# Low halves of the transposed tokens moved from GpSimd to VectorE, with new orders of work

## The edit

GpSimd keeps the powers and the last normalizations; `transposed_lo` becomes a `tensor_sub` of VectorE. VectorE and ScalarE get new orders in the loop and the wind-down, and TensorE in the wind-down. The parts left out reorder the same calls.

```diff
 # GpSimd
-            def transposed_lo(g, parity, c):
-
-                pool.wait_ge(xt_hi_done, C * g + c + 1)
-                nc.gpsimd.tensor_tensor(xt_lo[parity][:, c, :], xt_raw[parity][:, c, :], xt_hi[parity][:, c, :],
-                                        ALU.subtract).then_inc(xt_lo_done, 1)
-
-            for c in range(C):
-                transposed_lo(0, 0, c)
             def body(i, parity, finish=True, close=True):
-                if close:
-                    inverse_deviations(i - 2)
-                transposed_lo(i + 1, 1 - parity, 0)
-                transposed_lo(i + 1, 1 - parity, 1)
-                transposed_lo(i + 1, 1 - parity, 2)
-                transposed_lo(i + 1, 1 - parity, 3)
                 inverse_norms(i)
+                if finish:
+                    inverse_deviations(i - 1)
...
 # ScalarE, body
-                transposed_hi(i + 1, 1 - parity, 0)
                 take_here("y", 4)
                 if finish:
                     cross_rows(i - 1)
+                    exponential(i - 1)
+                transposed_hi(i + 1, 1 - parity, 0)
+                if close:
+                    normalize(parity, 0, i - 1)
                 take_here("y", 6)
-                if finish:
-                    exponential(i - 1)
                 transposed_hi(i + 1, 1 - parity, 1)
                 if close:
-                    normalize(parity, 0, i - 1)
                     normalize(parity, 1, i - 1)
-                transposed_hi(i + 1, 1 - parity, 2)
-                if close:
                     normalize(parity, 2, i - 1)
-                take_here("u", 0)
-                transposed_hi(i + 1, 1 - parity, 3)
                 if finish:
                     cross_k(i - 1)
-                take_here("u", 2)
+                transposed_hi(i + 1, 1 - parity, 2)
+                transposed_hi(i + 1, 1 - parity, 3)
+                take_here("u", 0)
                 if close:
                     normalize(parity, 3, i - 1)
                 copy_p(i, 0, finish)
+                take_here("u", 2)
...
 # VectorE
+            def transposed_lo(g, parity, c):
+
+                dve.wait_ge(xt_hi_done, C * g + c + 1)
+                nc.vector.tensor_sub(xt_lo[parity][:, c, :], xt_raw[parity][:, c, :],
+                                     xt_hi[parity][:, c, :]).then_inc(xt_lo_done, 1)
+
             for c in range(C):
                 turn_squares(0, 0, c)
+            for c in range(C):
+                transposed_lo(0, 0, c)
...
                 take_here("y", 1)
-                if finish:
-                    add_turned(i - 1, 1)
-                if close:
-                    add_residual(i - 2, parity, 3)
                 turn_squares(i + 1, 1 - parity, 0)
                 if finish:
                     spread_norms(i - 1)
                 if close:
+                    add_residual(i - 2, parity, 3)
+                if finish:
+                    add_turned(i - 1, 1)
+                take_here("y", 5)
+                if close:
                     layer_variance(T * (i - 1))
+                turn_squares(i + 1, 1 - parity, 1)
+                turn_squares(i + 1, 1 - parity, 2)
                 if finish:
                     clamp_distances(i - 1)
-                turn_squares(i + 1, 1 - parity, 1)
-                take_here("y", 5)
+                    cosines(i - 1, after_att)
                 if close:
                     layer_shift(i - 1)
                 if finish:
-                    cosines(i - 1, after_att)
-                take_here("y", 7)
-                if finish:
                     row_sums(i - 1, after_att)
-                turn_squares(i + 1, 1 - parity, 2)
-                turn_squares(i + 1, 1 - parity, 3)
-                if finish:
                     row_scales(after_att)
                     scale_rows(after_att)
                     mix_kernels(after_att)
+                take_here("y", 7)
                 take_here("u", 1)
+                transposed_lo(i + 1, 1 - parity, 0)
+                turn_squares(i + 1, 1 - parity, 3)
+                transposed_lo(i + 1, 1 - parity, 1)
+                transposed_lo(i + 1, 1 - parity, 2)
+                take_here("u", 3)
+                transposed_lo(i + 1, 1 - parity, 3)
                 if finish:
                     add_residual(i - 1, 1 - parity, 0)
                     add_residual(i - 1, 1 - parity, 1)
-                take_here("u", 3)
                 diagonals(i, 0)
...
 # TensorE, wind_down
                 def between_a1():
-                    attend(Z, 1, 0)
-
-                def between_a2():
+                    inner_products(A, 0, 2, winding=True)
+
+                def between_a3():
                     inner_products(B_, 1, 0, winding=True)
                     inner_products(B_, 1, 1, winding=True)
                     inner_products(B_, 1, 2, winding=True)
                     inner_products(B_, 1, 3, winding=True)
 
-                def between_a3():
-                    attend(A, 0, 0, winding=True)
+                def between_b0():
+                    attend(A, 0, 1, winding=True)
...
-                inner_products(A, 0, 2, winding=True)
+                of_a("u", 1, halfway=between_a1)
                 inner_products(A, 0, 3, winding=True)
-                of_a("u", 1, halfway=between_a1)
+                attend(Z, 1, 0)
                 begin(B_, 1, winding=True)
-                attend(Z, 1, 1)
                 of_b("y", 1)
                 of_b("y", 2)
+                attend(Z, 1, 1)
...
-                of_a("u", 2, halfway=between_a2)
+                of_a("u", 2)
                 of_a("u", 3, halfway=between_a3)
-                of_b("u", 0)
-                attend(A, 0, 1, winding=True)
+                attend(A, 0, 0, winding=True)
+                of_b("u", 0, halfway=between_b0)
                 of_b("u", 1)
                 of_b("u", 2)
                 of_b("u", 3)
```

More of the change, by code:

```diff
@@ L405, in wind_down @@
             def wind_down():
[L406 to L410, removed]
                 inverse_norms(A)
@@ L584, in wind_down @@
                 of_a("y", 3)
-                squares(Z - 1, 0, 3)
-                cross_rows(Z)
                 transposed_hi(B_, 1, 0)
                 transposed_hi(B_, 1, 1)
+                cross_rows(Z)
                 of_a("y", 4)
+                transposed_hi(B_, 1, 2)
                 of_a("y", 6)
+                transposed_hi(B_, 1, 3)
                 exponential(Z)
+                squares(Z - 1, 0, 3)
+                copy_p(A, 0)
                 of_a("u", 0)
+                cross_k(Z)
+                cross_p(A, 0)
                 normalize(0, 0, Z)
[L594 to L597, removed]
                 copy_p(A, 1)
+                of_b("y", 0)
+                of_b("y", 2)
                 normalize(0, 1, Z)
[L600 to L606, removed]
                 cross_rows(A)
                 of_b("y", 3)
+                cross_p(A, 1)
+                squares(Z, 1, 0)
+                normalize(0, 2, Z)
                 exponential(A)
+                of_b("y", 4)
+                of_b("y", 6)
                 normalize(0, 3, Z)
+                squares(Z, 1, 1)
                 squares(Z, 1, 2)
                 squares(Z, 1, 3)
-                of_b("y", 4)
-                of_b("y", 6)
+                of_a("u", 2)
+                cross_k(A)
+                copy_p(B_, 0)
                 normalize(1, 0, Z + 1)
-                copy_p(B_, 0)
                 normalize(1, 1, Z + 1)
-                cross_k(A)
                 copy_p(B_, 1)
-                cross_p(B_, 0)
                 normalize(1, 2, Z + 1)
                 normalize(1, 3, Z + 1)
+                cross_p(B_, 0)
                 cross_p(B_, 1)
-                of_a("u", 2)
                 cross_rows(B_)
@@ L631, in wind_down @@
                 squares(A, 0, 3)
+                cross_k(B_)
                 of_b("u", 2)
-                cross_k(B_)
                 squares(B_, 1, 0, T)
@@ L885, in wind_down @@
                 after_z, after_a, after_b = (stage(att_step, ATT, g) for g in (Z, A, B_))
+                add_residual(Z - 1, 0, 3)
                 of_a("y", 1)
                 turn_squares(B_, 1, 0)
-                add_residual(Z - 1, 0, 3)
+                spread_norms(Z)
                 turn_squares(B_, 1, 1)
+                turn_squares(B_, 1, 2)
+                transposed_lo(B_, 1, 0)
+                turn_squares(B_, 1, 3)
+                of_a("y", 5)
                 add_turned(Z, 1)
[L892 to L895, removed]
+                transposed_lo(B_, 1, 1)
                 clamp_distances(Z)
-                of_a("y", 5)
+                transposed_lo(B_, 1, 2)
+                of_a("y", 7)
                 cosines(Z, after_z)
-                of_a("y", 7)
                 row_sums(Z, after_z)
@@ L903, in wind_down @@
                 mix_kernels(after_z)
+                layer_variance(T * (Z))
                 diagonals(A, 0)
```

(28 more changed lines are left out.)

## The program it belongs to

```python
z_l, z_g, v = (einsum('bnd,ed->bne', h, W) for W in (W_lang, W_grav, W_V))
zn  = z_l / maximum(norm(z_l, axis=-1), EPS)
A_l = maximum(einsum('bnd,bmd->bnm', zn, zn), 0) * not_eye
d2  = maximum(sq + swap(sq) - 2 * einsum('bnd,bmd->bnm', z_g, z_g), 0)   # sq = sum(z_g * z_g)
A_g = exp(-d2 / (2 * sigma**2)) * not_eye
K_l, K_g = (A * mask / maximum((A * mask).sum(-1), EPS) for A in (A_l, A_g))
K   = w_l * K_l + (1 - w_l) * K_g
out = layernorm(x + einsum('bne,de->bnd', einsum('bnm,bmd->bnd', K, v), W_O))
```

## Baseline

| | |
|---|---|
| median time | 522.13 us |
| profiled execution: its own time, its span | 522.68 us, 520.9 us |
| granted clock of TensorE, mean | 0.995 |
| TensorE matmul / weight load, busy | 507.2 us (97%) / 395.5 us (76%) |
| VectorE, ScalarE, GpSimd busy | 391.7 us (75%), 350.9 us (67%), 123.5 us (24%) |
| GpSimd's 64 low halves | 84.8 us, 1329 ns each |
| TensorE waits for ScalarE's crossed K | 12 times, 3.1 us by the view of waits |
| one group in the loop, last product of the fourth U to the next one | 412.92 to 442.71 us, 29.79 us |

### Its profile

The page is one execution under the profiler, slowest core; times in us unless marked ns, Lnnn a source line. Parts: engine busy times, 40 slices in busy tenths (PEclk is TensorE's granted clock), DMA queues, the critical chain, the costliest instruction groups (busy, mean ns, idle before and its releaser), DMA issues.

```text
span 520.9 us, 9453 instructions
## 1 busy us (share of the span) xinstructions
PE 507.2 (97%) x3183; PEld 395.5 (76%) x3183; DVE 391.7 (75%) x910; ACT 350.9 (67%) x791; POOL 123.5 (24%) x116
## 2 busy tenths in 40 slices
PE   8999999999999999999999999999999999999993
PEld 7978887777868687777868777786868777786771
DVE  4843467788878777887877777887877888887874
ACT  4645264857667684867758585766768486779763
POOL 0033111230402132230312223040212223022113
PEclk9999999999999999999999999999999999999998
DMA  8790405053270817235090725427071623501334
GB/s 295 135 219 6 77 0 82 1 103 141 34 209 0 197 45 159 83 62 180 7 232 2 161 81 89 153 33 209 0 178 63 143 99 60 183 21 42 142 121 161
DMA packets 152247, 54.81 MB, mean 105 GB/s; under 512 B 133796, under 2 KB 133796, under 8 KB 152228
## 3 DMA queue, kind: packets, MB, share of 16 engines
q1 hardware_dynamic: 152064, 54.54, 40.3%
q10 hardware_dynamic: 164, 0.03, 0.0%
HBM read 37.78 MB, written 16.78 MB: 105 GB/s over the span
## 4 chain that ended last, share of the span: by engine, by line
PE 73%; DVE 20%; issue 4%; ACT 2%; DVEq 0%; ACTq 0%
PE ring L1069 44%; PE p_bank L1112 11%; PE o_bank L1138 6%; PE ring L1091 5%; DVE att L785 4%; DVE k_sb L799 3%; PE ring L1004 3%; DVE y L733 3%; DVE row_scale L792 2%; DVE xt_raw L707 2%; DVE att L795 2%; DVE deg L786 2%; ACT k_turned L516 2%; PE p_bank L978 1%; PE o_bank L978 1%
## 5 line engine op out<-in xcount | busy, mean ns | idle before, releaser
L378 POOL TENSOR_TENSOR xt_lo<-xt_raw,xt_hi 128x512 fp32r<-128x512 f32 x64 | 84.8, 1329 | 118.8 <-ACT xt_hi L473 118.8
L483 ACT COPY y<-ring 64x512 f32<-64x512 f32 x160 | 92.8, 580 | 20.2 <-PE ring L1069 17.4
L1069 PE MATMUL ring<-wvo_hi,xt_lo 128*128 128x512 f32 x256 | 101.0, 394 | 3.1 <-ACT k_turned L516 3.1
L1069 PE MATMUL ring<-xt_hi,tri_hi 128*128 128x512 f32 x256 | 101.5, 396 | 0.0
L1069 PE MATMUL ring<-wvo_hi,xt_hi 128*128 128x512 f32 x256 | 100.2, 391 | 0.0
L1069 PE MATMUL ring<-xt_lo,tri_hi 128*128 128x512 f32 x256 | 99.7, 390 | 0.0
L1069 PE MATMUL ring<-xt_hi,tri_lo 128*128 128x512 f32 x256 | 99.7, 390 | 0.0
L1069 PE MATMUL ring<-wvo_lo,xt_hi 128*128 128x512 f32 x256 | 99.6, 389 | 0.0
L733 DVE COPY y<-ring 64x512 f32<-64x512 f32 x96 | 65.7, 684 | 20.8 <-PE ring L1069 19.7
L810 DVE SCALAR_TENSOR_TENSOR x_res<-o_bank,x_res 128x512 f32<-128x512 f32 x58 | 40.0, 689 | 35.4 <-PE o_bank L1138 35.0
L1112 PEld LDWEIGHTS p_bank<-y,xt_raw 128*64 128x64 f32 x1024 | 55.6, 137 | 11.8 <-issue 11.8
(11 more groups left out here) (115 smaller groups left out, 656.1 us busy)
## 6 DMA issues: line engine op xcount, KB each, us to landing
x_in<-in_x_dram SPq DMA_DIRECT2D x64, 256.0 KB, 4.4
x_res<-in_x_dram SPq DMA_DIRECT2D x16, 1024.0 KB, 5.0
out_dram<-x_res SPq DMA_DIRECT2D x64, 256.0 KB, 2.9
x_res<-in_L_gnn_W_lang_dram SPq DMA_DIRECT2D x4, 256.0 KB, 3.4
x_in<-in_L_gnn_W_O_dram SPq DMA_DIRECT2D x4, 256.0 KB, 4.9
x_res<-in_L_gnn_W_grav_dram SPq DMA_DIRECT2D x4, 256.0 KB, 5.9
xt_raw<-in_L_gnn_W_V_dram SPq DMA_DIRECT2D x4, 256.0 KB, 6.1
mask<-in_adj_dram ACTq DMA_DIRECT2D x2, 16.0 KB, 5.2
```

The source lines that it names most:

```text
L378: nc.gpsimd.tensor_tensor(xt_lo[parity][:, c, :], xt_raw[parity][:, c, :], xt_hi[parity][:, c, :], ALU.subtract).then_inc(xt_lo_done, 1)
L483: done = nc.scalar.copy(dst, bank_of(i, use, winding)[rows, :])
L1069: done = nc.tensor.matmul(dst[:], lhs_t, rhs, start=m == 0 and not begun, stop=m == len(terms) - 1)
```

## Measured

The edit saved 1.2% of the run time.

The change makes the kernel faster: 515.66 us, median of 4 runs (515.32 to 515.85), against 522.03 us before (4 runs, 521.85 to 522.35); ratio 0.9877, 95% interval 0.9860 to 0.9894. The span of the profiled execution fell from 520.9 to 514.0 us.

What follows compares the result with a forecast made beforehand. TensorE was taken to bound the kernel, a group of 512 tokens every 29.79 us; removing 12 to 13 waits for K of 0.41 us, some 5 us, from 522.03 us gave 517.0 us, range 515.6 to 519.0.

Steps and rivals of the forecast that it cites:

- Contention with GpSimd made K late: VectorE's chain from distances to K: slow beside GpSimd's subtractions; if that is contention, their leaving gives back about 2.1 us a group.
- The orders put K well ahead of its use: Loop: three of four subtractions and the seventh Y's copy go behind K, so K is crossed about 5 us before wanted.
- The worth of one wait: Last product of the fourth U: starts 0.64 us after the one before instead of 0.227, so each wait costs 0.41 us.
- The number of waits: TensorE's waits for crossed K: 12 in the table, 13 groups with a predecessor, so 12 to 13 on the path.
- VectorE can bear the low halves: VectorE, 75% busy: four subtractions add 2.7 us a group, 2.1 us comes back, so it gains only 0.6 us.
- the later copy of the seventh Y: Loop: this copy, put behind K, still comes some 3 us before the fourth U wants its bank.
- the last low half and the two residual sums behind the copy of the fourth U: End of each group on VectorE: these are done about 1.4 us before TensorE asks for them.
- the case for a slower kernel: VectorE's work behind the fourth U's copy keeps TensorE waiting 0.6 us a group, not 0.41: about 524.5 us; chance slower 0.04.
- The last two groups: Wind-down: little expected; last group's K has 12 matmuls, 2.7 us, less to hide behind, costing up to half a microsecond.

## Looking back

### Why the prediction was right, and where its size was off

**The main cause.** The change took away TensorE's wait for the crossed K (the K that VectorE has turned and ScalarE has copied across the partitions), which stood ahead of the last product of the fourth U in 12 groups. K had been late because VectorE's operations on it were held up by GpSimd's subtractions; taking the subtractions away and putting K earlier in VectorE's order each removes the wait. A group went from 29.79 to 29.26 us, and 12 x 0.53 = 6.3 us is the gain of 6.4 us (522.03 to 515.66). The forecast was this mechanism, 517.0 us with a range of 515.6 to 519.0. The median lies 0.06 us above the lower edge and one of the four runs, 515.32 us, below it: that the time still fell inside the range was partly luck.

**Contention with GpSimd made K late: right.** With GpSimd's subtraction cut to one column of 512 and nothing else changed, VectorE's mask product, row scales and sum of the kernels fell from 1503, 790 and 1153 ns to 679, 167 and 424 ns, and the kernel took 515.89 us with no wait for K. The Trainium skill, "SBUF — State Buffer", section "Who interferes with whom", says that a VectorE instruction with two SBUF inputs contends with a GpSimd instruction that reads SBUF, and that the loser blocks for the whole instruction. The traces agree: in one group of the kernel before, the mask product, the row scales and the sum ended 0.55, 0.04 and 0.29 us after a subtraction of GpSimd that was under way when they began, while a reciprocal, with one input, kept its 0.20 us inside one.

**The orders put K well ahead of its use: right, and more than was needed.** In the change the copies that cross K end at 428.56 + 1.22 = 429.78 us and the last product of the fourth U starts at 435.87, 6.1 us later, where about 5 us was forecast. ScalarE's copies in the trace after:

```profile
428.56 1.22 ACT L498 COPY k_turned<-k_turned 32x128 f32<-32x128 f32 x4
```

The forecast told of both parts in one sum; it didn't say that each suffices. With the new orders and GpSimd still subtracting, the kernel took 517.24 us with no wait for K, although the sum of the kernels still took 1158 ns; with the old orders and only the low halves moved it took 516.61 us, also with no wait for K. In both a group took 29.26 us. More than half of what is left above 515.66 us was lost in the last two groups, 0.9 and 0.7 us.

**The worth of one wait: this term was too small.** The forecast priced a wait at 0.41 us, the lateness of the one product behind it, and summed 5 us. By the period of the loop it was worth 0.53 us. The next product, too, came late: 0.44 us after the delayed one (412.92 to 413.36) in the kernel before, instead of 0.32 us (435.87 to 436.19) in the change. The weight loads of the kernel before point to a reason:

```profile
412.05 0.19 PEld L1069 LDWEIGHTS ring<-wvo_lo,xt_hi 128*128 128x128 f32 x1
412.92 0.19 PEld L1069 LDWEIGHTS ring<-wvo_hi,xt_lo 128*128 128x128 f32 x1 [0.69 <-ACT k_turned L516]
413.35 0.21 PEld L1138 LDWEIGHTS o_bank<-u,k_turned 64*64 64x64 f32 x8 [0.24 <-issue]
```

The load stands behind the same wait and begins only with the product, at 412.92, where an undisturbed load runs one product ahead (the load at 412.05 is for the product at 412.27). Much the same, 0.11 us, came on top of a wait of 1.48 us when, in the change, VectorE's row scales, scaling and mixing of K were put behind the copy of the second U and two low halves; that kernel took 536.56 us, 20.9 us more. That the load's late start is the cause of the extra 0.12 us is read from these times; no run took it apart. The number of waits was 12, the lower of the two that were forecast. TensorE did not wait in the first of the 13 groups; there the mask product and the sum met no subtraction and took 0.68 and 0.42 us.

**VectorE can bear the low halves: right.** A rise of 0.6 us a group was forecast, some 10 us in all; its busy time rose by 1.7 us (391.7 to 393.4). The forecast left out two more operations with two inputs that became shorter, the scaling of the rows (758 to 690 ns) and the shift of the layer norm (316 to 161 ns), 3.4 us together; the rest of the gap isn't accounted for, and it doesn't matter for the time. Neither the later copy of the seventh Y nor the last low half and the two residual sums behind the copy of the fourth U made TensorE wait in the loop, so the case for a slower kernel didn't come about.

**The last two groups: little, as forecast.** Up to half a microsecond was to be lost there. From the first product with K of the loop's last group to the idle products near the end it was 65.81 us before and 65.87 us after. In the change TensorE has no wait there.

### What to carry to other kernels

When a short VectorE operation on two SBUF tensors takes several times what the same operation takes elsewhere in the trace, look for a GpSimd operation on SBUF that ends just before it does: work given to GpSimd can lengthen the very chain that TensorE waits for and relieve VectorE by little (taking it back cost VectorE 1.7 us of busy time here). Price a wait of TensorE by the period of the loop or from start to start across two products, not by the idle time in the view of waits (3.1 us there, 6.3 us in the loop). And where two parts of a change can each remove the same wait, their gains don't add: try each alone before giving the credit to one.

### What was not expected of the hardware

An operation of 128x8 elements took 0.94 us instead of 0.17 us beside a GpSimd subtraction of 1.29 us: what was lost here is about the rest of GpSimd's instruction, however small VectorE's own is. GpSimd itself lost little by it: its subtraction took 1329 ns on average in the kernel before, and the shortest of the 64 took 1278 ns; the same subtraction took 674 ns on VectorE. And TensorE's wait for K cost 0.11 to 0.12 us beyond its own length in the two kernels where it was followed, with the weight load starting only after the wait.
